# Two attention stages of a fused transformer kernel: masking moved to GpSimd, key copies shared with ScalarE, table arithmetic moved one stage ahead

### What is the reference?

```python
# first cross attention
scores = jnp.einsum('bhqd,bhkd->bhqk', qh, kh) * scale
mask = jnp.arange(Lkv)[None, :] <= jnp.arange(Lq)[:, None]
scores = jnp.where(mask[None, None], scores, -jnp.inf)
attn = jax.nn.softmax(scores, axis=-1)
out = jnp.einsum('bhqk,bhkd->bhqd', attn, vh)
...
# second feed-forward
y = jax.nn.gelu(y @ w1 + b1) @ w2 + b2
...
# second cross attention
scores = jnp.einsum('bhqd,bhkd->bhqk', Q, K) / jnp.sqrt(jnp.float32(Dk))
decay = -time_decay * jnp.abs(pos[:, None] - pos[None, :])
attn = jax.nn.softmax(scores + decay[None, None, :, :], axis=-1)
ctx = jnp.einsum('bhqk,bhkd->bhqd', attn, V)
```

### What does the change do?

In the first cross attention: the mask product on the scores is gone; GpSimd zeroes the exponentials above the diagonal in PT with affine_select instead, and the product with V waits for that (`kept`). From quad 7 on, GpSimd makes the masked copies of K for two heads of a quad and ScalarE those for the other two, behind its exponentials. Six quads are formed ahead rather than five. GpSimd waits for all four normalised groups before it fills SEL. In the second cross attention: the tables live in a tensor of their own and are built during the second feed-forward, by GpSimd (`tables_filled`) and VectorE (three pieces, behind the statistics of groups 0, 1 and 2); their transposes and copies stand at the head of the first block, and eight warming matmuls rather than 14 follow them; the 16 warming matmuls at its end are gone. The code of the pieces is the old code, cut in three.

```diff
+        def tables_filled(pool, tab, n_):
...
+        def decay_begun(dve, tab, n_):
...
+        def decay_factors(dve, tab, n_):
...
+        def decay_placed(dve, tab, n_):
...
@@ feed_forward
                             dve.bn_stats(ST[:, 6 * k:6 * k + 6], X[:, k * D:(k + 1) * D]).then_inc(n_("stats"), 1)
+                        if tab and g < 3:
+                            (decay_begun, decay_factors, decay_placed)[g](dve, tab, n_)
...
+                    if tab:
+                        tables_filled(pool, tab, n_)
                     values_cleared(pool, range(2, B), sem(f"v{L}_filled"))
@@ cross_causal
-            AHEAD = 5
+            AHEAD = 6
+            SHARED = 7
...
-            def masked(pool, n):
+            def masked(pool, n, heads=4):
...
+                    pool.wait_ge(n_("hn"), NG)
                     pool.wait_ge(n_("rows_of"), 1)
...
                             pe.wait_ge(n_("masked"), n + 1)
+                            wait(pe, "masked_act", n - SHARED + 1)
...
                         last = pe.matmul(to[:, S:NCOL], keys[:, P:S], QS[:, c + P:c + S], start=False, stop=True,
                                          skip_group_check=True)
-                        last = pe.matmul(to[:, 0:NCOL].rearrange("p (x c) -> p x c", c=P)[:, 0:3:2, :], identb[:, :],
-                                         over(MASK, 2), start=False, stop=True, skip_group_check=True)
                         last.then_inc(n_("S"), 1)
...
-                            pe.wait_ge(n_("exp"), slot(4 * q + 3) + 1)
+                            pe.wait_ge(n_("kept"), 4 * q + 4)
...
-                    for n in range(4, NQ):
-                        wait(pool, "S", 4 * (n - HELD + 1))
+                    for n in range(4, SHARED):
                         masked(pool, n)
-                        if n % 4 == 1:
-                            split(n // 4 - 1)
-                        if n in (6, 7, 8, 10):
-                            bias_added((6, 7, 8, 10).index(n))
-                    split(B - 1)
+                    split(0)
+                    bias_added(0)
+                    for h in range(NH):
+                        b, m = divmod(h, H)
+                        pool.wait_ge(n_("exp"), slot(h) + 1)
+                        kept = PT[:, h % 8, 0:NCOL].rearrange("p (x c) -> p x c", c=P)[:, 0:3:2, :]
+                        pool.affine_select(out=kept, in_=kept, compare_op=ALU.is_ge, fill=0.0, base=0,
+                                           pattern=[[0, 2], [1, P]], channel_multiplier=-1).then_inc(n_("kept"), 1)
+                        n = h // 4 + SHARED
+                        if h % 4 == 0 and n < NQ:
+                            wait(pool, "S", 4 * (n - HELD + 1))
+                            masked(pool, n, 2)
+                        if m == 9 and b + 1 < B:
+                            split(b + 1)
+                        if h in (6, 14, 22):
+                            bias_added((6, 14, 22).index(h) + 1)
...
                         exponentials(n)
+                        q = n // 4 + SHARED
+                        if n % 4 >= 2 and q < NQ:
+                            wait(act, "S", 4 * (q - HELD + 1))
+                            c, x = quad(q)[2], n % 4
+                            copied = act.activation(held(q)[:, x * S:(x + 1) * S], KS[:, c:c + S].bitcast(F32),
+                                                    ACT.Copy, scale=BAND[:, x:x + 1])
+                            if x == 3:
+                                copied.then_inc(n_("masked_act"), 1)
@@ cross (second cross attention, first block)
-                        if g == 1 and not causal:
-                            block_tables(dve)
...
                     norm_stats_act(act, f"x{L}")
+                    if not causal:
+                        selections()
...
+                    if not causal:
+                        selections()
+                    warm(pe, bank(1, 3), 14 if causal else 8)
...
-                    pe.wait_ge(n_("table"), 5)
-                    if not causal:
-                        warm(pe, bank(0, 0), 16)
-                        pe.wait_ge(n_("decay_rows"), 16)
-                    pe.wait_ge(n_("low"), 2 * NG)
-                    pe.wait_ge(n_("v"), NG)
...
```

More of the change, by code:

```diff
@@ L477, in values_cleared, with score_tables @@
                     pool.memset(v[:, :, jj, :, 16 * jj + DH:16 * jj + DH + 1], 1.0).then_inc(done, 1)
-        def feed_forward(cx, L, func, eps, stats):
-            cut, at = arena(cx, SCRATCH)
+        def score_tables(cut, KT, NV):
+            tab = {name: cut(n) for name, n in (
+                ("KX", 4 * KT * P), ("MX", 2 * NV * P), ("EX", 2 * NV * P), ("DEC", P), ("gap", P), ("gapi", P),
+                ("posi", 2), ("pos", 2), ("dec", 4), ("below", 5), ("inside", 4), ("side", 12), ("lhs", 32), ("rhs", 64))}
+            tab["KX5"] = tab["KX"].rearrange("p (g t i r) -> p g t i r", g=4, t=KT, i=4)
+            tab["MX5"], tab["EX5"] = (tab[k].rearrange("p (v t i r) -> p v t i r", v=NV, t=2, i=4) for k in ("MX", "EX"))
+            tab["gapi"], tab["posi"] = tab["gapi"].bitcast(I32), tab["posi"].bitcast(I32)
+            tab["side"] = tab["side"].rearrange("p (s r) -> p s r", s=3)
+            tab["lhs"] = tab["lhs"].rearrange("p (t r x) -> p t r x", t=2, r=4)
+            tab["rhs"] = tab["rhs"].rearrange("p (v t r x) -> p v t r x", v=2, t=2, r=4)
+            return tab
@@ new lines, in tables_filled @@
+        def tables_filled(pool, tab, n_):
+            zero, table = n_("zeroed"), n_("table")
+            for name in ("KX", "MX", "EX"):
+                pool.memset(tab[name], 0.0).then_inc(zero, 1)
+            pool.memset(tab["below"], 1.0).then_inc(zero, 1)
+            pool.iota(tab["gapi"], pattern=[[-1, P]], base=0, channel_multiplier=1).then_inc(n_("iota"), 1)
+            pool.iota(tab["posi"], pattern=[[P, 2]], base=0, channel_multiplier=1).then_inc(n_("iota"), 1)
+            pool.wait_ge(zero, 4)
+            for g in range(4):
+                pool.memset(tab["KX5"][:, g, :, :, 2 * g:2 * g + 2], -1.0).then_inc(table, 1)
+            pool.affine_select(out=tab["below"], in_=tab["below"], compare_op=ALU.is_ge, fill=0.0, base=-1,
+                               pattern=[[32, 5]], channel_multiplier=-1).then_inc(table, 1)
@@ new lines, in decay_begun @@
+        def decay_begun(dve, tab, n_):
+            dec, side, lhs, rhs, inside, below, pos, posi, gap, gapi, DEC, KX5, MX5, EX5 = (
+                tab[k] for k in ("dec", "side", "lhs", "rhs", "inside", "below", "pos", "posi", "gap", "gapi", "DEC",
+                                 "KX5", "MX5", "EX5"))
+            s = n_("d")
+            dve.wait_ge(n_("table"), 5)
+            dve.tensor_tensor(inside, below[:, 1:5], below[:, 0:4], ALU.subtract).then_inc(s, 1)
+            dve.wait_ge(sem("rows_loaded"), 16)
+            dve.tensor_scalar(dec[:, 0:1], row("decay"), 1.0, None, ALU.mult).then_inc(s, 1)
+            dve.tensor_tensor(side[:, 0, :], below[:, 0:4], below[:, 1:5], ALU.add).then_inc(s, 1)
+            dve.wait_ge(n_("iota"), 2)
+            dve.tensor_copy(gap, gapi).then_inc(s, 1)
+            dve.tensor_copy(pos, posi).then_inc(s, 1)
+            dve.wait_ge(s, 5)
+            dve.tensor_copy(dec[:, 1:2].bitcast(F32R), dec[:, 0:1]).then_inc(s, 1)
+            dve.tensor_scalar(side[:, 0, :], side[:, 0, :], -1.0, None, ALU.add).then_inc(s, 1)
+            dve.tensor_scalar(side[:, 1, :], below[:, 0:4], 0.0, 1.0, ALU.mult, ALU.add).then_inc(s, 1)
+            dve.tensor_scalar(side[:, 2, :], below[:, 0:4], 0.0, -1.0, ALU.mult, ALU.add).then_inc(s, 1)
+            dve.scalar_tensor_tensor(out=gap, in0=gap, scalar=-1.0, in1=gap, op0=ALU.mult,
+                                     op1=ALU.max).then_inc(s, 1)
+            dve.wait_ge(s, 10)
+            dve.tensor_tensor(dec[:, 2:3], dec[:, 0:1], dec[:, 1:2], ALU.subtract).then_inc(s, 1)
+            dve.wait_ge(s, 11)
+            dve.tensor_scalar(DEC, ident[:, :], dec[:, 0:1], -1.0, ALU.mult, ALU.mult).then_inc(s, 1)
@@ new lines, in decay_factors @@
+        def decay_factors(dve, tab, n_):
+            dec, side, lhs, rhs, inside, below, pos, posi, gap, gapi, DEC, KX5, MX5, EX5 = (
+                tab[k] for k in ("dec", "side", "lhs", "rhs", "inside", "below", "pos", "posi", "gap", "gapi", "DEC",
+                                 "KX5", "MX5", "EX5"))
+            s = n_("d")
+            dve.wait_ge(s, 12)
+            for t in range(2):
+                for x in range(2):
+                    dve.tensor_scalar(lhs[:, t, :, x], inside, pos[:, t:t + 1], -1.0, ALU.mult, ALU.mult)\
+                        .then_inc(s, 1)
+                    dve.tensor_scalar(lhs[:, t, :, 2 + x], inside, dec[:, 1 + x:2 + x], None, ALU.mult)\
+                        .then_inc(s, 1)
+                for v in range(2):
+                    of = side[:, (0, 1, 2)[v - t], :]
+                    for x in range(2):
```

(127 more changed lines are left out.)

### What did one profiled run look like?

One profiled execution on the slowest core, in us unless ns is written; L12 is line 12 of the kernel. 1 busy time (PEld: TensorE's weight loads), 2 busy tenths in 40 slices (PEclk: granted clock), 3 DMA queues, 4 the chain that ended last, 5 costly groups with the idle time before them and its releaser, 6 DMA issues. The chain is left out here.

```text
span 973.1 us, 18340 instructions
## 1 busy us (share of the span) xinstructions
PE 889.3 (91%) x7230; PEld 536.0 (55%) x7230; DVE 526.0 (54%) x1384; ACT 405.5 (42%) x741; POOL 185.1 (19%) x325
## 2 busy tenths in 40 slices
PE   3789789999998889999968999999989999999996
PEld 2547456777774555554645556555554444444442
DVE  4562756555523977995373665666235133443354
ACT  2343344555556643123344065555544633333310
POOL 4305516444303103641110100100000000000000
PEclk9999899999999999998998999999999999999999
DMA  5000100000000000000000000000031687676777
GB/s 193 1 1 1 44 0 2 2 1 1 2 1 1 1 1 0 1 1 0 21 24 1 1 4 3 3 3 4 2 114 67 135 184 163 145 167 141 163 171 175
DMA packets 12677, 47.27 MB, mean 49 GB/s; under 512 B 1840, under 2 KB 3888, under 8 KB 8496
## 3 DMA queue, kind: packets, MB, share of 16 engines
q1 hardware_dynamic: 12592, 46.10, 19.4%
HBM read 44.52 MB, written 1.57 MB: 47 GB/s over the span
## 5 line engine op out<-in xcount | busy, mean ns | idle before, releaser
L2421 PE MATMUL PS<-AR 128*128 128x512 f32 x256 | 126.6, 594 | 4.8 <-DVE AR L2330 4.8
L2391 PE MATMUL PS<-AR 128*128 128x512 f32 x256 | 126.2, 593 | 0.0
L1600 DVE TENSOR_REDUCE AR<-PS 128x2 f32<-128x512 f32 x128 | 88.5, 691 | 65.5 <-PE PS L1472 63.8
L1687 ACT ACTIVATE AR<-PS 128x512 f32<-128x512 f32 x128 | 76.4, 597 | 66.6 <-PE PS L1472 66.4
L1078 ACT ACTIVATE AR<-PS 128x384 f32<-128x384 f32 x128 | 62.7, 491 | 58.7 <-PE PS L886 58.7
L2330 DVE TENSOR_TENSOR AR<-AR,VA 128x512 f32<-128x512 f32 x64 | 43.8, 691 | 79.0 <-PE PS L2421 47.9
L2421 PEld LDWEIGHTS PS<-AR 128*128 128x128 f32 x256 | 48.3, 190 | 67.4 <-issue 57.2
L2391 PEld LDWEIGHTS PS<-AR 128*128 128x128 f32 x256 | 48.3, 190 | 58.7 <-issue 57.8
L674 POOL TENSOR_TENSOR RING<-KS,AR 128x1024 fp32r<-128x1024 f32 x32 | 60.6, 1897 | 54.1 <-PE PS L886 27.7
L990 DVE TENSOR_REDUCE AR<-PS 128x2 f32<-128x512 f32 x64 | 43.6, 688 | 45.8 <-PE PS L866 42.6
L1430 PE MATMUL PS<-QS,KS 32*128 32x256 f32 x256 | 63.5, 327 | 2.9 <-ACT AR L1687 1.6
(11 more groups left out here) (350 smaller groups left out, 1814.7 us busy)
## 6 DMA issues: line engine op xcount, KB each, us to landing
AR<-gates SPq DMA_DIRECT2D x64, 512.0 KB, 6.5
AR<-in_ctxT SPq DMA_DIRECT2D x8, 256.0 KB, 3.1
AR<-in_wup SPq DMA_DIRECT2D x8, 256.0 KB, 4.9
AR<-in_wdown SPq DMA_DIRECT2D x8, 256.0 KB, 6.1
W<-in_wts SPq DMA_DIRECT2D x2, 768.0 KB, 9.0
X<-in_x SPq DMA_DIRECT2D x4, 256.0 KB, 3.9
out_x<-AR SPq DMA_DIRECT2D x4, 256.0 KB, 2.1
RO<-in_rows SPq DMA_DIRECT2D x1, 738.0 KB, 6.4
```

The costliest lines, as they stand in the source:

```text
L1600: dve.tensor_reduce(M[b % 2][:, :, pos_], PS[:, a % 3, 0:NCOL].rearrange("p (x c) -> p x c", x=NBLK), AX_X, ALU.max).then_inc(n_("max"), 1)
L1687: act.activation(PT[:, h % 8, 0:NCOL], PS[:, 3 + slot(h) % 3, 0:NCOL], ACT.Exp)\
L2391: pe.matmul(to, WU[:, k * P:(k + 1) * P], chunk(HT, c), start=True, stop=True)\
L2421: pe.matmul(acc(c), WD[:, k * P:(k + 1) * P], hw[n % 3], start=False, stop=True, skip_group_check=True).then_inc(m_("down"), 1)
```

### What were the times without the change?

| what | value |
|---|---|
| time, median of 3 | 974.64 us (972.62 to 975.93) |
| the profiled execution | 974.84 us, span 973.1 us |
| mean granted TensorE clock | 0.986 |
| PE busy | 889.3 us (91%) |
| DVE busy | 526.0 us (54%) |
| ACT busy | 405.5 us (42%) |
| POOL busy | 185.1 us (19%) |
| loop of the first cross attention | about 140 to 296 us of the span |
| second feed-forward | ends at about 482 us |
| second cross attention, first block | about 483 to 533 us |

### Did it help?

The kernel now needs 2.3% less time.

The kernel after takes 951.72 us (median; 950.9 to 954.3), the kernel before beside it 974.83 us: a ratio of 0.977, 95% interval 0.9745 to 0.9796. That is 23.1 us less, where the forecast time of 959.0 us meant about 16; the time lies in the forecast range, 0.7 us above its lower bound. In the profiled executions the span fell by 23.0 us, from 973.1 to 950.1.

The account below looks back on a forecast made before the run. TensorE was taken to set the pace in the first cross attention and to idle behind VectorE's table arithmetic in the second. Net 3 us and 13 us sum to 16, so 959.0 us, range 951 to 966.

Parts of the forecast that it names:

- the tables: Second cross attention and feed-forward: idle 6.1 us and half-clock stretch go (about 9), next loop about 5 earlier, feed-forward minus 1; net 13 us.
- the rewritten loop: First cross attention: mask saving of about 14 us less copy waits, longer entry and batch boundaries; net 3 us.
- Mask product: First cross attention: each mask product holds TensorE about 0.12 us; without it 128 heads save about 14 us at most.
- Wait for ScalarE's copies: First cross attention: TensorE waits about 0.35 us per quad for ScalarE's last half copy; 25 quads take 9 us back.
- Entry and batch boundaries: First cross attention: the sixth quad ahead lengthens the entry by about 0.7 us net; batch boundaries take about 1.5.
- The strongest way to the other side: Exponential, GpSimd select, value product chain stalls TensorE 0.7 us in each of 32 quads: 22 us, giving 981; slower 0.04.

### Why was the prediction right on the tables and on the wait for ScalarE, and short by GpSimd's new wait?

The kernel became 23 us faster, 974.8 to 951.7, for three causes. The forecast was 959.0 us, about 16 less: 13 from the tables and 3 from the rewritten loop. Moving the table arithmetic of the second cross attention into the feed-forward gave 13.1 us: with this move alone, that stage's first block took 36.65 us instead of 50.1 and the feed-forward 0.36 more. A one-line wait that holds GpSimd's copies back until VectorE has normalised all groups gave 5.7 us: with this wait alone added to the kernel before, the first block of the first cross attention took 35.76 us instead of 41.43. The rewrite of the loop itself (mask off TensorE, copies shared, longer lead) gave 1.5 us, 155.55 to 154.07. The last 3 us fell in the causal attention, which nobody edited. That the time still lies inside the forecast range, 0.7 us above its lower bound, is in part luck: two gains that were not in the sum, of 5.6 and 3.0 us, came, and the loop gave 1.5 us less than forecast; nothing in the forecast had set the lower bound with them in mind.

Step by step:

- **Tables: 13 us net forecast, 13.1 measured.** TensorE's idle stretch of 6.1 us behind VectorE's table arithmetic and the half clock after it both went, which gave 9.0 us where 9 were forecast. The transposes left the stage's end, which gave 5.2 where 5 were forecast. One microsecond was taken off for the feed-forward; it cost 0.36, since VectorE had sat idle there for 2 to 6 us ahead of each group. The transposes at the stage's head, which were taken to fit into the warming, cost 0.7.
- **Mask product: 0.12 us each forecast, 0.08 measured.** The 0.12 came from a share of columns, and for 128 heads it makes 15 us, not the 14 that stood in the sum. Without the product, two heads between which scores for a later quad (four heads) are formed lie 0.76 us apart instead of 0.84; at that rate 128 heads save 10 us to start from.
- **Wait for ScalarE's copies: 0.35 us in each of 25 quads forecast, 9 us in all.** ScalarE makes the last copy of a quad behind an exponential, and TensorE wants it one head later. The profile names this wait in 13 of the 25 quads, with 0.33 us each and 4.3 us in all. The starts show more: in the 25 quads the first product of a new quad began 0.19 to 0.64 us behind the last score product, against 0.06 us where nothing held it, and that makes 9.4 us (in two quads the profile names VectorE's maxima instead). With the lead, the number of quads whose scores TensorE forms ahead, cut from six to five, the copies are due a quad later; that wait vanished, the entry to the loop fell by 1.84 us, the loop's stage from 154.07 to 146.68 us and the kernel to 944.5. So nearly the whole gain of the mask was given back to a wait that the change itself made. The copy took 0.51 us where 0.35 was estimated, and it began 0.37 us after the exponential before it began, where its 0.49 us were counted in full; the two errors cancelled, so the size of this wait was in part luck.
- **Entry and batch boundaries: losses of 0.7 us net and 1.5 forecast.** The sixth quad lengthened the entry, from the loop's first product to its first head, by 1.83 us; the loop then has one quad less to form. No view shows a loss of 1.5 us at the batch boundaries (a batch is sixteen heads): six waits of 0.22 us for ScalarE's outputs that the loop had before are not there after. Together with the mis-sized mask, the loop gave 1.5 us where 3 were forecast.
- **The step that failed: the sum left out a line of the diff.** The wait of GpSimd for the normalised groups was read as ordering without a price. The trace before showed its price: four VectorE normalisations of 128 columns took 3.23 and 4.29 us, beside 2.14 us for eight of them (101.2 to 103.4) when GpSimd was still, and TensorE was idle 4.26 us behind them and then ran at half clock (granted clock 0.50). With the wait taken out of the kernel after, all three numbers returned (3.38, 4.30, 4.27 us), and the block took 42.26 us instead of 35.81.

  What VectorE met there is in the rows: the longest single normalisation took 1.93 us, as long as one GpSimd copy (1.9 to 2.0), and VectorE's sums with one operand in PSUM were not slowed (0.86 us for four). The Trainium skill, SBUF — State Buffer, section Who interferes with whom, says that VectorE copies, casts and tensor_scalar operations that can use two ports share a pair of ports with GpSimd, and that the one who comes first holds it for its whole instruction. The trace agrees: 1.93 us for one operation that takes 0.33 by itself. The runs show the lengthening, and that it goes when GpSimd waits; they do not show the ports. DMA traffic was alike in both kernels (45 and 47 GB/s from 105 to 116 us).
- **The strongest way to the other side**, stalls of the value products (those with V) behind exponential and GpSimd's zeroing, did not happen. It was put at 0.7 us in each of 32 quads. After, GpSimd's zeroing ended one idle stretch of the products, 0.56 us, and four of their weight loads, 0.2 to 0.9 us, all behind 265 us and so at the end of the loop, which ends at 288.65. The zeroing took 0.41 us; ahead of that no view shows TensorE waiting for it.
- **Not settled: the causal attention, 85.3 to 82.3 us.** PE timeline and windows view of the same work near its end, before and then after (window: length, busy PE, PEld, DVE, ACT, POOL, granted clock):

```profile
436.91 0.46 PE L2185 MATMUL PS<-W,AR 128*128 128x128 f32 x2 [1.94 <-DVE VA L2080]
...
439.05 0.77 PE L2185 MATMUL PS<-W,AR 128*128 128x128 f32 x2 [0.92 <-DVE VA L2080]
```

```profile
438.74:442.74 4.00, 3.69 (x10) 1.81 (x11) 1.05 (x4) 0.28 (x1) 0.00 (x0) 0.50 0.00 0
```

```profile
430.35 0.46 PE L2233 MATMUL PS<-W,AR 128*128 128x128 f32 x2 [1.94 <-DVE VA L2128]
...
432.49 0.46 PE L2233 MATMUL PS<-W,AR 128*128 128x128 f32 x2 [0.92 <-DVE VA L2128]
```

```profile
432.18:436.18 4.00, 3.38 (x17) 1.77 (x17) 1.62 (x6) 0.28 (x1) 0.00 (x0) 1.00 0.00 0
```

  Before, TensorE ran there at half clock (1.2 GHz) after idle stretches of 1.94 and 0.92 us; after, the same two stretches were there, and the clock stayed full. The kernel with only the tables moved took 85.33 us there, with only the GpSimd wait 83.10, and every kernel with the new loop 82.30 or 82.31. When the stage begins does not decide it: with the GpSimd wait taken out of the kernel after, it began at 361.44 us, as before, and took 82.30. Why the clock fell in one case and not in the other stays open.

### What carries over to other kernels?

Price every line of a diff, waits too: a wait that keeps GpSimd still while VectorE runs tensor_scalar operations or casts between SBUF tiles can be worth more than a rewritten loop (here 5.7 us against 1.5). When work leaves the limiting engine for another, ask when its result is due: here copies that were due one head after they were made cost nearly the whole gain, and due a quad later they cost nothing. Table work that holds up the limiting engine can cost twice: here as 6.1 us of idle time, and as half clock behind it. It belongs in a stage where its own engine waits anyway.

### What did the runs show of the hardware?

A VectorE tensor_scalar of 128 columns between SBUF tiles took 0.33 us alone and up to 1.93 us beside GpSimd tensor_tensor and cast instructions; sums with one operand in PSUM beside them did not change (0.86 us for four). Such a lengthening was seen under GpSimd memsets too: in the feed-forward after, a VectorE cast of 128 columns begun at 454.97 us, under GpSimd's memsets, took 1.18 us, where the same cast took 0.22 us before, in the second cross attention's first block with GpSimd still. No run took these memsets away. The rows are from the timelines of VectorE and GpSimd after, and of VectorE before:

```profile
454.97 1.18 DVE L517 CAST TAB<-TAB 128x128 f32<-128x128 int32 x1
```

```profile
450.65 5.42 POOL L472 MEMSET VA<- 128x1024 f32 x6
```

```profile
502.21 0.22 DVE L1196 CAST AR<-AR 128x128 f32<-128x128 int32 x1
```

A fall to half clock can come and go in work that nobody changed: the second cross attention's loop took 186.7 to 186.9 us in five profiled kernels and 195.2 us in one, where the granted clock of its last 22.6 us was 0.64.
